# Gates in a table of their own, x requested at once, two pairs conditioned early

### What is the reference?

```python
w = weights[conditions]
xf = jnp.einsum('bct,bcd->bdt', x, w).reshape(N, H)        # N = 2048, H = 512
gate = jax.nn.softmax(jnp.einsum('nh,eh->ne', xf, Wr), axis=-1)
top2_val, top2_idx = jax.lax.top_k(gate, 2)
...
rank = (jnp.cumsum(onehot, axis=0) * onehot).sum(-1)
w_assign = jnp.where(rank <= cap, flat_val, 0.0)
...
g = jax.nn.silu(jnp.einsum('nh,eih->eni', xf, Wg))         # E = 8, I = 352
u = jnp.einsum('nh,eih->eni', xf, Wu)
out_e = jnp.einsum('eni,ehi->enh', g * u, Wd)
x = x + jnp.einsum('ne,enh->nh', comb, out_e)
```

### What was edited?

The rows of the HBM table lose the gates (512 values instead of 520), and the gates get a table of 2048 x 8 values, stored once and gathered with a second indirect transfer for each tile. A row buffer is gathered into again once its last tile has been turned (`xT_ps`), where it was once that tile's output had been scaled (`y_ok`); the gates' buffer still waits for the latter. The stores of the rows no longer wait for the gates. All blocks of x are requested without waiting for earlier ones. Two pairs of tiles are conditioned ahead of the last logits, and their copies stand around the first half of the exponentials. The logits are in four groups, the last two tiles in banks of their own. VectorE turns five tiles instead of eight, ScalarE eleven. The first expert's down weights are loaded behind the tables' stores, the first quarter of the output's filling moves behind the gathers with the rest, and 18 matmuls instead of 16 run after the lists (`KEEP_WARM`).

```diff
...
@@ -36,16 +36,17 @@
 XR = 4
 NM = TT // 2
 HALF = TT // 2
-HG = H + E
 AQ = 8
 BEFORE_RANKS = 4
-EARLY_OUT = 1
+EARLY_OUT = 0
 HELD = 3
-W0_EARLY = 2
-LG = ((0, 3), (3, 5), (5, NM))
+W0_EARLY = 1
+LG = ((0, 3), (3, 5), (5, 7), (7, NM))
+GATED = 2 * LG[1][1]
+EARLY_PAIRS = 2
 WARM_UP = 10
-KEEP_WARM = 16
+KEEP_WARM = 18
@@ -76,7 +77,8 @@
-    xf_dram = nc.dram_tensor("xf_dram", (N, HG), F32, kind="Internal").ap()
+    xf_dram = nc.dram_tensor("xf_dram", (N, H), F32, kind="Internal").ap()
+    gates_dram = nc.dram_tensor("gates_dram", (N, E), F32, kind="Internal").ap()
     ctx = ExitStack()
     with ctx:
         def sb(name, shape, dt=F32):
@@ -152,20 +154,23 @@
-        tiles = sb("tiles", [P, TT * HG])
-        xf_sb = tiles[:, :].rearrange("p (j h) -> p j h", h=HG)
-        xg = tiles[:, 0:TPE * HG].rearrange("p (t h) -> p t h", h=HG)
-        y_sb = tiles[:, TPE * HG:TPE * (HG + H)].rearrange("p (t h) -> p t h", h=H)
-        wsel_sb = tiles[:, 0:CP * D]
+        tiles = sb("tiles", [P, TT * H])
+        gate = sb("gate", [P, TT, E])
+        gate_g = sb("gate_g", [P, TPE, E])
+        xf_sb = tiles[:, :].rearrange("p (j h) -> p j h", h=H)
+        xg = tiles[:, 0:TPE * H].rearrange("p (t h) -> p t h", h=H)
+        y_sb = tiles[:, TPE * H:TPE * 2 * H].rearrange("p (t h) -> p t h", h=H)
+        wsel_sb = tiles[:, TT * H - CP * D:TT * H]
         pick_p = (turned_sb[:, :, :, :].rearrange("p r k c -> p (r k c)").bitcast(F16)
                   .rearrange("p (g q a) -> p g q a", q=P, a=AQ))
         low_banks = [pb(f"bank{n}") for n in range(4)]
         ps_lg = pb2("bank4_5")
-        bank = low_banks + [ps_lg[:, 0, :], ps_lg[:, 1, :]] + [pb("bank6"), pb("bank7")]
+        ps_last = pb2("bank6_7")
+        bank = low_banks + [ps_lg[:, 0, :], ps_lg[:, 1, :], ps_last[:, 0, :], ps_last[:, 1, :]]
         ps_tT = ps_xf = bank[0:XR]
         ps_xrT, ps_xr = bank[6:8]
         ps_total = bank[6][:, 0:E * (A + 1)]
@@ -205,6 +210,7 @@
         xf_ps = sem("xf_ps")
         xf_ok = sem("xf_ok")
         xf_out = sem("xf_out")
+        gates_out = sem("gates_out")
         oh_ok = sem("oh_ok")
         rank_ps = sem("rank_ps")
         more_ok = sem("more_ok")
@@ -219,6 +225,7 @@
         whi_ok = sem("whi_ok")
         wlo0_ok = sem("wlo0_ok")
         wlo_ok = sem("wlo_ok")
+        gate_in = [sem(f"gate_in{t}") for t in range(TPE)]
         xg_in = [sem(f"xg_in{t}") for t in range(TPE)]
         xT_ps = sem("xT_ps")
         xhi_ok = sem("xhi_ok")
@@ -246,16 +253,23 @@
-        TURN_DVE = [1, 2, 5, 6, 9, 10, 13, 15]
+        TURN_DVE = [1, 2, 5, 6, 9]
         TURN_ACT = [j for j in range(TT) if j not in TURN_DVE]
         def group_of(j):
             return [g for g, (a, b) in enumerate(LG) if a * 2 <= j < b * 2][0]
+        def lg_view(a, b):
+            banks, first = (ps_lg, 0) if b <= LG[2][1] * 2 else (ps_last, LG[3][0] * 2)
+            return (banks[:, :, (a - first) // 2 * E:(b - first) // 2 * E]
+                    .rearrange("p o (j e) -> p j o e", e=E))
         def lg_of(j):
-            return ps_lg[:, j % 2, j // 2 * E:(j // 2 + 1) * E]
+            return lg_view(j // 2 * 2, j // 2 * 2 + 2)[:, 0, j % 2, :]
         def tile(i, s):
             return i * PASS + s
@@ -326,11 +340,8 @@
             load_x(0)
             load_x(1)
             sp.dma_start(wr_sb[:, :, :], wr[:, :, :]).then_inc(wr_in, 16)
-            sp.wait_ge(x_in[0], 16)
-            load_x(2)
-            load_x(3)
-            sp.wait_ge(x_in[1], 16)
-            load_x(4)
+            for m in range(2, NM):
+                load_x(m)
             def place(j):
@@ -340,8 +351,6 @@
             sp.wait_ge(wsel_in, 16)
             for j in range(HALF, TT):
                 place(j)
-                if j in (10, 13, 15):
-                    load_x(j // 3 + 2)
             def load_unit(e, u):
@@ -359,7 +368,7 @@
             sp.wait_ge(pad_ok, 1)
-            for u in range(NU):
+            for u in range(KH):
                 load_unit(0, u)
@@ -372,14 +381,17 @@
             for q in range(EARLY_OUT):
                 init_out(q)
-            sp.wait_ge(gates_ok, 1)
-            with sp.Fori(0, TT // 2 - 1) as m:
+            for m in range(NM - 1):
                 sp.wait_ge(xf_ok, m * 2 + 2)
-                sp.dma_start(xf_t[:, bass.ds(m * 2, 2), :],
-                             xf_sb[:, bass.ds(m * 2, 2), :]).then_inc(xf_out, 16)
+                sp.dma_start(xf_t[:, m * 2:m * 2 + 2, :],
+                             xf_sb[:, m * 2:m * 2 + 2, :]).then_inc(xf_out, 16)
             for j in range(TT - 2, TT):
                 sp.wait_ge(xf_ok, j + 1)
                 sp.dma_start(xf_t[:, j:j + 1, :], xf_sb[:, j:j + 1, :]).then_inc(xf_out, 16)
+            sp.wait_ge(gates_ok, 2)
+            sp.dma_start(gates_dram.rearrange("(j p) e -> p j e", p=P),
+                         gate[:, :, :]).then_inc(gates_out, 16)
+            load_unit(0, KH)
             sp.wait_ge(xg_in[0], 16)
             for u in range(NU):
@@ -460,11 +472,21 @@
                 if n >= TPE:
-                    pool.wait_ge(y_ok, n - TPE + 1)
+                    pool.wait_ge(xT_ps, n - TPE + 1)
                 nc.gpsimd.indirect_dma_start(
                     out=xg[:, n % TPE, :], out_offset=None, in_=xf_dram[:, :],
                     in_offset=bass.IndirectOffsetOnAxis(ap=src_row[:, n:n + 1], axis=0),
                 ).then_inc(xg_in[n % TPE], 16)
+            def gather_gates(n):
+                if n >= TPE:
+                    pool.wait_ge(y_ok, n - TPE + 1)
+                nc.gpsimd.indirect_dma_start(
+                    out=gate_g[:, n % TPE, :], out_offset=None, in_=gates_dram[:, :],
+                    in_offset=bass.IndirectOffsetOnAxis(ap=src_row[:, n:n + 1], axis=0),
+                ).then_inc(gate_in[n % TPE], 16)
             def scatter(n):
@@ -481,10 +503,14 @@
             for n in range(AHEAD):
                 gather(n)
+            pool.wait_ge(gates_out, 16)
+            for n in range(AHEAD):
+                gather_gates(n)
             pool.wait_ge(lists_ok, 2)
             for n in range(NT):
                 if n + AHEAD < NT:
                     gather(n + AHEAD)
+                    gather_gates(n + AHEAD)
                 if n == HELD:
                     pool.wait_ge(out_init, 16 * (TT // XR + 1))
                 if n >= HELD:
@@ -514,17 +540,29 @@
                 act.wait_ge(raw_in[u], (e + 1) * (16 if u < KH else 32))
                 nc.scalar.activation(whi[:, half, a:b], raw[:, a:b], ACT.Copy).then_inc(whi_ok, 1)
+            def exps(h):
+                act.wait_ge(sub_ok, (1, 3)[h])
+                js = (slice(0, GATED), slice(GATED, TT))[h]
+                nc.scalar.activation(ex[:, js, :], lg[:, js, :], ACT.Exp).then_inc(ex_ok, 1)
+            for n in range(2):
+                xf_copy(n, n)
+            exps(0)
+            for n in range(2, XR):
+                xf_copy(n, n)
             for u in range(W0_EARLY):
                 w_high(u, 0, 0)
-            act.wait_ge(sub_ok, 1)
-            nc.scalar.activation(ex[:, :, :], lg[:, :, :], ACT.Exp).then_inc(ex_ok, 1)
-            for n in range(XR):
-                xf_copy(n, n)
-            with act.Fori(1, TT // XR) as i:
+            for n in range(XR, XR + 2):
+                xf_copy(n, n - XR)
+            exps(1)
+            for n in range(XR + 2, 2 * XR):
+                xf_copy(n, n - XR)
+            with act.Fori(2, TT // XR) as i:
                 for s in range(XR):
                     xf_copy(i * XR + s, s)
-            for u in range(W0_EARLY, NU):
+            for u in range(W0_EARLY, KH):
                 w_high(u, 0, 0)
             def x_high(i, s, n):
@@ -545,7 +583,8 @@
                 if known(i, s) >= TPE:
                     act.wait_ge(y_out[s % TPE], expert(i, s) * 16)
-                gates = xg[:, s % TPE, bass.ds(H + expert(i, s), 1)]
+                act.wait_ge(gate_in[s % TPE], (expert(i, s) + 1) * 16)
+                gates = gate_g[:, s % TPE, bass.ds(expert(i, s), 1)]
                 nc.scalar.activation(y_sb[:, s % TPE, :], ps_y[s % 2][:, :], ACT.Copy,
                                      scale=gates).then_inc(y_ok, n)
@@ -568,6 +607,7 @@
             act.wait_ge(consts, IDENT)
             nc.scalar.activation(g_sb[:, 0:1], ident[:, 0:1], ACT.Silu).then_inc(silu_warm, 1)
             x_high(0, 0, 1)
+            w_high(KH, 0, 0)
             act.wait_ge(silu_warm, 1)
             act.wait_ge(more_ok, 1)
             over_slots(act, step)
@@ -653,29 +693,40 @@
                     xrT_copy(m - 1)
                 if m >= 2:
                     xr_sum(m - 2)
-                if m in (5, 6):
-                    top_two(m - 5)
+                if m in (6, 7):
+                    top_two(m - 6)
+            def subtract(a, b):
+                nc.vector.tensor_tensor(lg[:, a:b, :].rearrange("p (j o) e -> p j o e", o=2),
+                                        lg_view(a, b),
```

(45 more changed lines are left out.)

### What does the profiler show before the change?

How to read it: one execution, slowest core, us unless ns; L and a number is a source line. 1 busy time by engine, 2 the same in 40 slices (tenths; PEclk the granted TensorE clock), 3 DMA queues, 4 the chain that set the end, 5 groups by cost and what they waited for, 6 DMA issues and landing times.

```text
span 301.2 us, 4857 instructions
## 1 busy us (share of the span) xinstructions
PE 276.7 (92%) x1733; PEld 239.9 (80%) x1734; DVE 127.2 (42%) x254; ACT 126.4 (42%) x209; POOL 122.2 (41%) x110
## 2 busy tenths in 40 slices
PE   8698793999999999999999999999999999999960
PEld 4453152998999989999999899999998999999940
DVE  3376971243344444533443446344434544422210
ACT  2122880144435445434444454445345545423220
POOL 5780006011138253734443336354744553464230
PEclk9899998799999999999999999999999999999996
DMA  6995685899339978768658676686979566464442
GB/s 225 308 364 207 241 324 130 333 356 350 127 100 125 262 133 194 194 157 171 138 104 203 132 179 173 161 164 146 235 162 209 160 139 105 70 120 56 48 59 36
DMA packets 25569, 53.49 MB, mean 178 GB/s; under 512 B 3856, under 2 KB 3984, under 8 KB 25552
## 3 DMA queue, kind: packets, MB, share of 16 engines
q0 software_dynamic: 9296, 21.67, 37.9%
q1 hardware_dynamic: 16256, 31.60, 31.9%
HBM read 32.74 MB, written 20.25 MB: 176 GB/s over the span
## 4 chain that ended last, share of the span: by engine, by line
PE 84%; DMA 6%; DVE 2%; issue 2%; ACT 2%; POOLq 1%; POOL 1%; SPq 0%; ACTq 0%; DVEq 0%
PE bank L942 46%; PE bank L963 23%; PE bank L924 5%; PE bank L974 4%; DMA x_sb<-x 3%; PE bank L803 2%; DMA xf_dram<-tiles 2%; ACT tiles L499 1%; PE bank L815 1%; PE bank L859 1%; DMA tiles<-xf_dram,src_row 1%; PE bank L826 1%; DVE i L632 1%; POOLq L81 1%; POOL out L476 1%
## 5 line engine op out<-in xcount | busy, mean ns | idle before, releaser
L464 POOL DMA_INDIRECT tiles<-xf_dram,src_row x40 | 40.3, 1007 | 119.3 <-ACT tiles L549 89.3
L476 POOL DMA_INDIRECT out<-tiles,dst_row x40 | 65.5, 1636 | 47.4 <-DMA out<-tiles,dst_row 26.3
L942 PE MATMUL bank<-whi,xhi 128*128 128x352 f32 x280 | 71.7, 338 | 1.1 <-ACT xhi L533 0.8
L942 PE MATMUL bank<-wlo,xhi 128*128 128x352 f32 x280 | 68.3, 325 | 0.0
L755 DVE TENSOR_TENSOR xlo<-bank,xhi 128x512 fp32r<-128x512 f32 x35 | 24.2, 692 | 84.7 <-ACT xhi L533 84.7
L942 PE MATMUL bank<-whi,xlo 128*128 128x352 f32 x280 | 57.2, 326 | 0.0
L942 PEld LDWEIGHTS bank<-whi,xhi 128*128 128x128 f32 x280 | 48.7, 192 | 4.8 <-issue 1.9
L942 PEld LDWEIGHTS bank<-wlo,xhi 128*128 128x128 f32 x280 | 49.6, 191 | 0.0
L533 ACT ACTIVATE xhi<-bank 128x512 fp32r<-128x512 f32 x35 | 20.9, 599 | 63.3 <-PE bank L924 63.3
L942 PEld LDWEIGHTS bank<-whi,xlo 128*128 128x128 f32 x280 | 47.4, 191 | 0.0
L963 PE MATMUL bank<-whi,hhi 128*128 128x512 f32 x105 | 44.3, 422 | 0.5 <-DVE hlo L780 0.5
(11 more groups left out here) (98 smaller groups left out, 213.6 us busy)
## 6 DMA issues: line engine op xcount, KB each, us to landing
raw<-wgu SPq DMA_DIRECT2D x32, 352.0 KB, 4.2
x_sb<-x SPq DMA_DIRECT2D x8, 512.0 KB, 6.2
raw<-wd SPq DMA_DIRECT2D x8, 512.0 KB, 3.9
out<-x_sb SPq DMA_DIRECT2D x4, 1024.0 KB, 7.9
xf_dram<-tiles SPq DMA_DIRECT2D x7, 520.0 KB, 4.2
raw<-wd SPq DMA_DIRECT2D x8, 192.0 KB, 4.9
out<-x_sb SPq DMA_DIRECT2D x1, 1280.0 KB, 12.4
tiles<-xf_dram,src_row POOLq DMA_INDIRECT x40, 4.8
```

Of the source, the lines that this page charges most:

```text
L464: nc.gpsimd.indirect_dma_start(out=xg[:, n % TPE, :], out_offset=None, in_=xf_dram[:, :], in_offset=bass.IndirectOffsetOnAxis(ap=src_row[: ...
L476: nc.gpsimd.indirect_dma_start(out=out[:, :], in_=y_sb[:, n % TPE, :], in_offset=None, out_offset=bass.IndirectOffsetOnAxis(ap=dst_row[:, ...
L942: last = nc.tensor.matmul(ps[:, 0:I], left[:, b, c], right[:, half, o:o + I], start=(k == 0 and left is xhi and right is whi), stop=(k == ...
```

### How long did it take before?

| what | us |
| --- | --- |
| median of 3 runs | 300.21 (298.84 to 301.19) |
| the profiled execution's own time | 302.95 |
| its span in the profile | 301.2 |
| TensorE matmul busy | 276.7 |
| VectorE, ScalarE, GpSimd busy | 127.2, 126.4, 122.2 |
| one gather of a tile, one scatter, on GpSimd | 1.007, 1.636 |
| ScalarE's 16 copies of conditioned tiles (L499) | from 30.57 to 39.78 |
| the lists of tokens are ready (L737) | 41.3 |
| first gather of rows (L464) | 46.11 |
| first gate and up products (L942) | 51.44 |

### Did it help?

Faster: a run takes 3.7% less time than it did.

| | median us | runs | ratio to before (95% interval) |
| --- | --- | --- | --- |
| before | 300.7 | 4 (298.84 to 301.27) | |
| changed | 289.35 | 4 (287.92 to 289.91) | 0.9626 (0.9567 to 0.9684) |

The change takes 11.35 us off. The profiled execution of the changed kernel took 288.85 us, with a span of 287.0 us. That of before took 302.95 us, 2.25 us above its median, so a difference between the two profiles, 14.1 us in all, is up to 2.8 us larger than what the medians show. The lead-in of that profile was late: two further traces with the loads, copies and stores of before (38 filling matmuls; a second gather a tile) start the first gather at 45.54 and 44.07 us, where it was 46.11.

What follows compares the result with a forecast made beforehand. Routing and conditioning were taken to bound the kernel until about 51 us, TensorE after; gains of 2.0 + 0.3 + 1.8 - 0.7 = 3.4 us, plus 1.2 us for the clock, took 300.2 to 295.6 us (292.0 to 299.3).

Steps and rivals of the forecast that it cites:

- behind them the store (4.61 us) and the first gather (3.39 us) follow as before: Lead-in, after the sixteen xf copies: store and first gather were to keep their lengths of 4.61 and 3.39 us.
- The lists: Lead-in: lists ready at 41.3 us, 4.8 us ahead of the gather, would move forward too and bind little.
- x at once: Lead-in: with all blocks of x requested at once, most of TensorE's 2.7 us wait should go, gaining 2.0 us.
- The copies moved early: Four of sixteen xf copies move ahead of the last logits: 2.3 us less 0.5 us lying between, gaining 1.8 us.
- The 0.3 us for the routing: Routing, 20 to 30 us: three turn copies leave VectorE, two conditioned pairs enter TensorE's program; 0.3 us gained.
- The clock: First products run at granted clock 0.67 behind TensorE's idle gap; that gap should shorten, gaining 1.2 us on top.
- The second gather: Steady part: one more gather a tile costs GpSimd some 1 us in tiles of 6.7 us, leaving that part unchanged.
- the strongest way to the other side: Later output filling and 32-byte gate gathers hold up first scatters, scaling waits for buffers in round two; about 302 us.
- The loss of 0.7 us: Lead-in: first expert's down weight (704 KB) loaded beside the first gathers, plus the gates' small packets, cost 0.7 us.
- The steady part: From about 51 us, with TensorE the limit (99.78 us busy from 100 to 200 us): should stay.

### Why was the prediction wrong?

The prediction was 295.6 us (292.0 to 299.3), faster at 0.68; measured were 289.35 us against 300.7. The side was right, and the gain was 11.35 us where 4.6 were forecast.

**The main cause is when the row table starts to be stored.** In the two profiles the first store moves forward by 8.95 us (31.97 to 23.02), the table is complete 8.6 us earlier (45.31 to 36.7) and the first gather starts 8.63 us earlier (46.11 to 37.48 us); against two other traces with the old lead-in, whose first gathers start at 45.54 and 44.07 us, it is 8.1 and 6.6 us. Where the first store comes late, the 4.2 MB last some 13.5 us from it on, whenever the copies end: 31.97 to 45.31 us before, 28.14 to 41.60 with the stores held until the gates were there, 27.52 to 41.14 without early pairs. In the changed kernel the 13.7 us (23.02 to 36.7) are as long for another reason: the copies pace the stores (SyncE waits 12.1 us for them, where it waited 1.7 us before), the last copy ends at 33.25 us and its store lands 3.4 us after its issue.

Holding the stores alone back to the gates, with every copy in its place, costs 5.7 us (295.06 against 289.35 us; 4.7 us by the ratios), about half of the gain. Taking the early pairs back costs 4.8 us (294.16 us; 4.1 by the ratios). These are the same microseconds, since either one puts the first store back to some 28 us: rows without gates and early pairs work only together. In the kernel before the gates alone held nothing back, as they were written at 31.59 us and the first pair's copies ended at 31.64. Storing half of the blocks a second time costs 5.7 us as well, with no copy later.

The step that failed is "behind them the store (4.61 us) and the first gather (3.39 us) follow as before": 4.61 us was taken for the latency of one store, and the last copy for what sets the end. But it was the last of nine in a full queue. In the changed kernel, with less queued ahead of it, the same store lands in 3.4 us. From the end of the last copy to the complete table it is 5.5 us before and 3.4 us after. The lists, forecast to bind little, didn't bind, but they are close now: 36.29 us against 36.7 us for the table. The row that told it was in the profile of before: from 36 to 40 us the DMA share is 1.03, at 382 GB/s. The Trainium skill, "DMA: Bandwidth & Descriptors", section "Bandwidth", puts the ceiling of SBUF's DMA ports at 435 GB/s, and the limit that binds between HBM and SBUF at about 358 GB/s a core. The windows read here stay below the first and above the second (382 GB/s before, 408 GB/s with the stores held), and for this case the measured rates decide.

**x at once**, forecast at 2.0 us by the one wait of 2.7 us, measured 2.5 us by the medians (291.85 us with x paced as before) and 1.4 us by the ratios, whose intervals overlap. The wait differs between executions: kernels with the old pacing stood 1.4, 2.1 and 2.7 us for x, and one with all blocks requested at once stood 1.6 us in its trace. The term is right in kind, and its size isn't settled.

**The copies moved early**, forecast at 1.8 us as four times 0.58 us less what stands between, are the mis-sized term: the last copy ends 2.3 us earlier by them, not far from the forecast, but the kernel gains 4.8 us, by their effect on the stores and on the clock of the first tiles. The 0.3 us for the routing was not tested by itself.

**The clock**, put at 1.2 us, was mis-sized too. From the first turn to the second tile's products it took 3.8 us instead of 6.5, 2.7 us less, as the first tiles now run at full clock. This comes with the earlier rows: with the stores held TensorE stood 5.1 us for the rows and the same stretch took 6.2 us, so 2.3 of the 5.7 us are the clock's. What the filling matmuls give is 1.05 us by the medians (290.4 us with 4 of them instead of 18) and 0.45 us by the ratios, which is not clear of noise; in the trace with 4 the second tile's products start 1.9 us later. With 18 they also end 1.2 us after the rows are there. But the mechanism, an idle gap that only has to be filled, is too simple: with 38 instead of 16 of them the kernel before gained nothing that the times show (0.9991, 0.9955 to 1.0027), and in the changed kernel the clock had fallen before them, behind a wait of 1.5 us. The section "Part 1: The HAM clock gate" of the Trainium skill's page "TensorE: Matmul & The Clock Gate" says that the clock has two settings and follows how busy the array has been. The windows agree as to the two, 0.50 and 1.00.

**The second gather** was forecast as free, with a loss as the strongest way to the other side. It gives 2.6 us (291.94 us without it in the changed kernel) or 3.6 us (297.35 us with it added to the kernel before), because GpSimd's closing drain is 5.6 to 6.0 us long with it and 8.5 to 8.7 us without. No step of the sum looked at the 8.7 us between the last scatter and the end of the span. Why the drain is shorter stays open. The feared hold-up of the scatters didn't come: TensorE is 100.00 us busy from 100 to 200 us.

**The loss of 0.7 us** for the down weights and the gates' packets is there in kind but costs nothing in the changed kernel's profile. The first gather lands in 3.7 us (37.48 to about 41.2) where it took 3.39, and in 4.7 to 4.8 us in three other traces with the new order of loads; the filling matmuls, which run until 42.47 us, hide most of it.

The three parts measured one at a time, for the early stores with the early pairs in place, for x and for the second gather, are 5.7, 2.5 and 2.6 us by the medians, 10.8 of the 11.35 us, and 4.7, 1.4 and 2.3 us by the ratios, 8.4 us. Each was measured by taking it back alone, so they need not add up. The steady part was forecast to stay as it was. Some 1.2 us, by which the stretch from the second tile's products to the last scatter is shorter (236.3 to about 235.1 us), come neither from the second gather (236.3 us with it in the kernel before) nor from the earlier release of the row buffers (235.3 us without that); their cause stays open.

### What carries over to other kernels?

When several transfers of one queue follow each other with the DMA engines full, the stage lasts from its first issue as long as its bytes need. Move the first one forward, and look at what holds it; part of the last one's time to landing is then queueing, not latency. This helps until the producer or another input becomes the limit: here the table, now paced by the copies, and the lists are complete within 0.5 us of each other. Ask for each dependency whether it holds all rows for a value that only a few bytes need, and then whether the data itself would be there earlier: here the wait for the eight gates cost nothing until copies ran ahead of them, and then half of the gain hung on it. And read what stands between the last piece of work and the end of the span: it may hang on something that no wait in the program names.

### What did the runs show of the hardware?

- GpSimd's drain at the end of the program took 8.5 to 8.7 us in the three kernels with 40 gathers and 40 scatters, and 5.6 to 6.0 us in those with 40 small gathers more, although the last scatter landed 4.5 to 4.8 us after its issue in all. With the extra indirect transfers the program ended sooner.
- The issue of a 512 KB store on SyncE's queue took 0.36 us where each store waited for its copy, and 1.2 us with a backlog of stores ahead of it.
- The granted clock fell to 0.50 behind a wait of only 1.5 us of TensorE (0.50 from 36 to 38 us) and was back at 1.00 by 42 us where filling matmuls ran on; where TensorE idled instead it stayed at 0.50 from 37 to 47 us. Without early pairs that wait was absent, and the clock was 1.00 from 36 to 40 us.
- 38 filling matmuls, up to 1.45 us before the gathered rows came, didn't keep the clock up for the first tile (0.83 from 50 to 60 us), and gave no time.
